# Order of the first four queries' rope, and of block 0's scores, on the way into an attention loop

### What is the reference?

```python
q = (query @ Wq).reshape(nb, q_len, H, D).transpose(0, 2, 1, 3)
k = (key @ Wk).reshape(nb, q_len, KVH, D).transpose(0, 2, 1, 3)
v = (value @ Wv).reshape(nb, q_len, KVH, D).transpose(0, 2, 1, 3)
q = q * cos + _rotate_half(q) * sin
k = k * cos + _rotate_half(k) * sin
...
scores = jnp.einsum('bhqd,bhkd->bhqk', q, k) / jnp.sqrt(jnp.float32(D))
scores = jnp.where(mask == 0, jnp.float32(-1000000000.0), scores)
attn = jax.nn.softmax(scores, axis=-1)
x = jnp.einsum('bhqk,bhkd->bhqd', attn, v)
x = x.transpose(0, 2, 1, 3).reshape(nb, q_len, H * D)
return x @ Wo
```

### What was edited?

The c22 tile of cycle 0, of the second half, was the third query to be roped; it goes behind the two c21 tiles, so the first half's four queries are the first four of the rope. In cycle 2 the pieces of the weights are made in the order W0, W1, W3, W2 (`PLACES` tells the waits of it). Block 0's scores go out ahead of cycle 2's second product (`m2(2, 0)`) and wait for four roped queries in place of five. On ScalarE block 0's exponentials and the softening (`first_soften`, the division by the sums) come ahead of copies of cycle 2 and one swap, and the rounding of the fourth output weight goes behind block 1's exponentials. VectorE's and GpSimd's lists follow.

```diff
 B11, B21, T3, B22, T1, T2, T4 = range(7)
 PIECES = 4
 W0, W3, W1, W2 = range(PIECES)
+PLACES = {2: (W0, W1, W3, W2)}
 U_V = 0
 U_K = U_V + KB * B
...
             return {0: 1, 1: 0}.get(p, p)
+        def place(piece, p, g):
+            first = isinstance(g, int) and g == 0
+            return PLACES.get(p, (W0, W3, W1, W2)).index(piece) if first else piece
         def pair_of(p):
             return early_pair[p] if p < PAIR else ring_a
...
                 if p == PAIR:
                     sp.wait_ge(k_lo, KV)
                 elif p > PAIR:
-                    sp.wait_ge(a_lo, PIECES * (p - 1) + W3 + 1 + g * (PIECES * PAIR))
+                    sp.wait_ge(a_lo, PIECES * (p - 1) + place(W3, p - 1, g) + 1 + g * (PIECES * PAIR))
                 for i in range(RA):
                     row = (group * GH + r + 2 * i) * P
                     sp.dma_start(pair_of(p)[:, i, :], wq[bass.ds(g * (GH * P) + row, P), :]).then_inc(
...
             def lo_w(piece, p, g):
                 hi, lo = w_hi[p % PAIR], w_lo[p % PAIR]
-                pool.wait_ge(a_hi, PIECES * nth(p) + piece + 1 + g * (PIECES * PAIR))
+                pool.wait_ge(a_hi, PIECES * nth(p) + place(piece, p, g) + 1 + g * (PIECES * PAIR))
                 if piece == W0:
                     dst, src, top = lo[:, A11:A12 + 1], chunks(pair_of(p)[:, 0, :]), hi[:, A11:A12 + 1]
                 elif piece == W3:
...
             rotate((KK, 0, 0), 0)
             rotate((KK + 1, 0, 0), 0)
             lo_w(W0, 2, 0)
+            lo_w(W1, 2, 0)
             lo_v(0, 0)
-            rotate((KK + 2, 0, 0), 1)
+            rotate((KK + 2, 0, 0), 0)
             rotate((KK + 3, 0, 0), 0)
-            rotate((KK + 4, 0, 0), 0)
             lo_w(W3, 2, 0)
-            lo_w(W1, 2, 0)
+            lo_w(W2, 2, 0)
+            rotate((KK + 4, 0, 0), 1)
             rotate((KK + 5, 0, 0), 1)
-            lo_w(W2, 2, 0)
-            rotate((KK + 6, 0, 0), 1)
             lo_wo(0, 0)
             lo_wo(0, 1)
+            rotate((KK + 6, 0, 0), 1)
             ROPE_HALF = (1, 0, 0, 0, 0, 1, 1, 1)
...
             hi_wo(0, 0)
             hi_wo(0, 1)
             keep_u(0, 0)
-            swap_c22(0, KK + 2, 0)
+            hi_w(W1, 2, 0)
             keep_u(1, 0)
-            swap_c21(0, KK + 3, 0)
+            swap_c21(0, KK + 2, 0)
+            swap_c21(1, KK + 3, 0)
             hi_w(W3, 2, 0)
-            swap_c21(1, KK + 4, 0)
-            hi_w(W1, 2, 0)
             hi_w(W2, 2, 0)
-            swap_c12(0, KK + 5, 0)
+            swap_c22(0, KK + 4, 0)
             keep_s(2, 0)
             hi_wo(0, 2)
-            swap_c22(1, KK + 6, 0)
-            hi_wo(0, 3)
-            keep_t(2, 0)
+            swap_c12(0, KK + 5, 0)
             def first_soften(p):
...
                 last.then_inc(soft_done, 1)
             exps(0, 1, True)
+            keep_t(2, 0)
+            first_soften(0)
+            swap_c22(1, KK + 6, 0)
             keep_u(2, 0)
             hi_w(W0, 3, 0)
-            first_soften(0)
             exps(1, 2, True)
+            hi_wo(0, 3)
             def step(g, b, first=False, lead=True, last=False):
                 n = b + g * B
...
             rope_query(None, 1, KK + 1, 0, 0, 1)
             stored(1)
             make_c22(0, 0)
-            rope_query(hold[:, 1, :], 2, KK + 2, 0, 1, 0)
             stored(3)
             make_c22(1, 0)
-            rope_query(None, 2, KK + 2, 0, 1, 1)
-            rope_query(bank_a[:, :], 2, KK + 3, 0, 0, 0)
-            rope_query(outp0[:, :], 3, KK + 4, 0, 0, 0)
+            rope_query(bank_a[:, :], 2, KK + 2, 0, 0, 0)
+            rope_query(outp0[:, :], 3, KK + 3, 0, 0, 0)
+            rope_query(None, 2, KK + 2, 0, 0, 1)
+            rope_query(None, 3, KK + 3, 0, 0, 1)
             stored(2)
             make_c12(0, 0)
-            rope_query(None, 2, KK + 3, 0, 0, 1)
-            rope_query(None, 3, KK + 4, 0, 0, 1)
             make_c12(1, 0, KK + 2)
-            rope_query(hold[:, 2, :], 0, KK + 5, 0, 1, 0)
+            rope_query(hold[:, 1, :], 2, KK + 4, 0, 1, 0)
             mask_scores(0, 0, 1)
             row_max(0, 1, True)
+            rope_query(None, 2, KK + 4, 0, 1, 1)
             make_c11(2, 0, KK + 1)
-            rope_query(None, 0, KK + 5, 0, 1, 1)
+            rope_query(hold[:, 2, :], 0, KK + 5, 0, 1, 0)
+            invert_sums(0, 1, True)
             mask_scores(1, 1, 2)
             row_max(1, 2, True)
-            invert_sums(0, 1, True)
+            rope_query(None, 0, KK + 5, 0, 1, 1)
             rope_query(hold[:, 3, :], 3, KK + 6, 0, 1, 0)
+            invert_sums(1, 2, True)
             rope_query(None, 3, KK + 6, 0, 1, 1)
-            invert_sums(1, 2, True)
             def first_wo(h):
...
                 return last
             def wait_piece(piece, p, g):
-                pe.wait_ge(a_lo, PIECES * nth(p) + piece + 1 + g * (PIECES * PAIR))
+                pe.wait_ge(a_lo, PIECES * nth(p) + place(piece, p, g) + 1 + g * (PIECES * PAIR))
             def m1(p, g, free):
...
             m4(1, 0)
             m3(0, 0)
             m3(1, 0)
-            m1(2, 0, U_K + KK + 4)
+            m1(2, 0, U_K + KK + 3)
+            pe.wait_ge(rope_done, KK + GH)
+            scores(0, 0, True)
             m2(2, 0)
-            pe.wait_ge(rope_done, KK + GH + 1)
-            scores(0, 0, True)
             m6(2, 0)
             scores(1, 0, True)
             m7(2, 0)
...
             pe.wait_ge(c11_done, PAIR)
             pe.wait_ge(c12_done, PAIR)
             pe.wait_ge(c22_done, PAIR)
-            pe.wait_ge(proj_free, U_K + KK + 5)
+            pe.wait_ge(proj_free, U_K + KK + 4)
             for b in range(B):
                 step(0, b, first=True)
             with pe.Fori(1, KV - 2) as g:
```

### Where does the old version spend its time?

How to read it: one execution, slowest core, us unless ns; L and a number is a source line. 1 busy time by engine, 2 the same in 40 slices (tenths; PEclk the granted TensorE clock), 3 DMA queues, 4 the chain that set the end, 5 groups by cost and what they waited for, 6 DMA issues and landing times.

```text
span 583.2 us, 10605 instructions
## 1 busy us (share of the span) xinstructions
PE 576.2 (99%) x2991; PEld 488.6 (84%) x2991; DVE 471.7 (81%) x764; ACT 406.3 (70%) x1078; POOL 430.8 (74%) x404
## 2 busy tenths in 40 slices
PE   9999999999999999999999999999999999999997
PEld 7788888877888888888888888888888888888885
DVE  5779797699797779877987798779877986797986
ACT  6377654797777767767776777777776776586655
POOL 5577699698986878688868886788678865446554
PEclk9999999999999999999999999999999999999999
DMA  8953526113301310131113110211122011100012
GB/s 278 367 166 97 169 90 216 38 37 103 97 19 56 91 55 20 54 90 54 32 40 90 54 54 20 88 54 54 36 72 69 3 57 54 36 20 0 19 38 90
DMA packets 30831, 44.85 MB, mean 77 GB/s; under 512 B 3024, under 2 KB 11600, under 8 KB 30800
## 3 DMA queue, kind: packets, MB, share of 16 engines
q1 hardware_dynamic: 30112, 43.56, 23.7%
q0 software_dynamic: 256, 0.52, 0.2%
q10 hardware_dynamic: 432, 0.40, 0.2%
HBM read 34.51 MB, written 9.96 MB: 76 GB/s over the span
## 4 chain that ended last, share of the span: by engine, by line
PE 92%; DVE 3%; issue 2%; ACT 2%; POOL 1%; DVEq 0%; ACTq 0%
PE score L1885 9%; PE outp L1909 9%; PE outp L1913 9%; PE outp L1917 8%; PE bank_a L1760 5%; PE bank_a L1762 5%; PE bank_a L1761 5%; PE probT L1964 4%; PE attnT L1746 2%; PE attnT L1747 2%; PE attnT L1748 2%; PE bank_c L1762 2%; PE bank_c L1760 2%; PE bank_c L1761 2%; PE bank_a L1746 1%
## 5 line engine op out<-in xcount | busy, mean ns | idle before, releaser
L543 POOL TENSOR_TENSOR rot<-rot,sinT 128x512 f32<-128x512 f32 x75 | 102.9, 1372 | 45.1 <-ACT rot L827 45.0
L1005 ACT ACTIVATE probs<-score,negmax 128x128 f32<-128x128 f32 x256 | 90.5, 366 | 28.6 <-DVE negmax L1415 28.6
L661 POOL TENSOR_TENSOR probs<-probs,rsum 128x512 f32<-128x512 f32 x62 | 67.1, 1083 | 44.2 <-DVE rsum L1421 44.2
L1909 PE MATMUL outp<-wo_hi,oT_hi 128*128 128x512 f32 x240 | 95.0, 398 | 0.2 <-DVE wo_lo L1482 0.2
L1913 PE MATMUL outp<-wo_lo,oT_hi 128*128 128x512 f32 x240 | 93.5, 391 | 0.3 <-POOL wo_lo L548 0.3
L1917 PE MATMUL outp<-wo_hi,oT_lo 128*128 128x512 f32 x240 | 83.4, 390 | 0.0
L1428 DVE TENSOR_TENSOR resid<-resid,outp 128x512 f32<-128x512 f32 x60 | 41.0, 684 | 48.8 <-PE outp L1917 46.9
L1885 PEld LDWEIGHTS score<-kT,qT 128*128 128x128 f32 x512 | 66.9, 191 | 4.9
L1257 DVE TENSOR_TENSOR qT<-qT,rot 128x512 f32<-128x512 f32 x57 | 68.5, 1205 | 2.9 <-POOL rot L543 0.5
L1132 ACT ACTIVATE oT_hi<-attnT 128x512 fp32r<-128x512 f32 x64 | 38.0, 594 | 43.1 <-PE attnT L1748 41.9
L1014 ACT ACTIVATE pT_hi<-probT 128x512 fp32r<-128x512 f32 x64 | 38.4, 599 | 42.5 <-PE probT L1964 41.9
(11 more groups left out here) (361 smaller groups left out, 1532.0 us busy)
## 6 DMA issues: line engine op xcount, KB each, us to landing
ring_b<-in_wo SPq DMA_DIRECT2D x32, 256.0 KB, 2.9
ring_a<-in_wq SPq DMA_DIRECT2D x28, 256.0 KB, 2.8
v_dram<-v_stage SPq DMA_DIRECT2D x16, 256.0 KB, 4.5
v_raw<-v_dram SPq DMA_DIRECT2D x16, 256.0 KB, 2.6
k_dram<-k_stage SPq DMA_DIRECT2D x14, 256.0 KB, 2.1
kT<-k_dram SPq DMA_DIRECT2D x14, 256.0 KB, 2.9
ctx_in<-in_ctx SPq DMA_DIRECT2D x8, 256.0 KB, 6.8
ring_b<-in_wv SPq DMA_DIRECT2D x8, 256.0 KB, 7.7
```

What stands on the lines that cost most here:

```text
L543: pool.tensor_tensor(rot_of(k0), rot_of(k0), sinT[:, half * W:(half + 1) * W], ALU.mult).then_inc(sin_done, 1)
L661: pool.tensor_tensor(probs[:, p], probs[:, p], rsum[:, p, :].unsqueeze(2).broadcast_to([P, GH, S]), ALU.mult).then_inc(soft_done, 1)
L1005: last = act.activation(probs[:, p, h, :], heads(score[p][:, :])[:, h, :], ACT.Exp, bias=negmax[:, p, h:h + 1], accum_out=sums[:, p, h:h + 1])
L1909: pe.matmul(ps[:, :], oT_hi[:, cols], wo_hi[:, h, :], start=h == 0, stop=False)
```

### What were the times without the change?

| | |
|---|---|
| median of 3 runs | 585.05 us (585.02 to 585.27) |
| the profiled execution's own time | 585.23 us |
| its span | 583.2 us |
| TensorE matmul busy | 576.2 us (99%) |
| VectorE busy | 471.7 us (81%) |
| GpSimd busy | 430.8 us (74%) |
| ScalarE busy | 406.3 us (70%) |
| TensorE's granted clock | 9 tenths or more in all 40 slices |

### Faster or slower?

Change in run time: +0.63%.

The changed kernel takes 588.67 us (median of 6 runs, 588.58 to 589.18), the kernel before 585.14 us beside it (6 runs, 584.67 to 585.49). The ratio is 1.0063, with a 95% interval of 1.0053 to 1.0074: slower by 3.5 us, where 0.9 had been forecast and 587.1 was the upper end of the range. The profiled execution took 588.70 us, its span is 586.7.

The account below looks back on a forecast made before the run. TensorE was taken as nearly full, its one sizeable wait (0.78 us, first value product) set by ScalarE's rounding. Terms +1.27, -1.1 and +0.7 us summed to +0.9 us, giving 585.9 us, range 584.2 to 587.1 us.

Parts of the forecast that it names:

- That the wait for block 0's low probabilities sets the first value product, and that ScalarE's rounding sets that wait: TensorE idles 0.78 us before the first value product at 130.41, set by ScalarE's in-order rounding of transposed probabilities at 128.81.
- That the shift of the rounding reaches TensorE whole: The +0.9 us at ScalarE's rounding was to reach TensorE in full, since the value product waits for it.
- One more swap in ScalarE's crowded stretch, +1.27 us: A swap of halves, two 0.63 us instructions at 111.23, moves into ScalarE's stretch beginning at 118.60: about +1.27 us.
- The stretch begins 1.1 us earlier: Roping the four first-half queries first frees a rotation buffer near 117.5, so ScalarE's crowded stretch begins earlier: -1.1 us.
- Idle inside the stretch 1.1 us: ScalarE's idle in the stretch was to grow from 0.41 to 1.1 us, above all for the reciprocal: +0.7 us.
- That the products and the loop behind stay as they are: The products, their number and the loop behind were to stay unchanged.
- The way to the other side: Block 0's softmax, begun about 1.4 us earlier, clears the transposes' short wait and TensorE's 0.78 us: 583.9 us.

### Why was the prediction wrong?

The main cause: on ScalarE, whose list is worked in order, block 0's exponentials and softening (the division by the sums) were put ahead of work that was ready, and the two results of VectorE that they need, the row maximum and the reciprocal of the sums, came late for them. ScalarE stood still for 1.66 and 1.37 us, and all that followed in its list, the rounding of block 0's transposed probabilities at the end, slid back. Put into the kernel before by itself, that order of ScalarE's list (with one sine product of GpSimd's that goes with it) took the time from 585.07 to 587.97 us, 2.90 us where the whole change took 3.53, and 587.48 in the one execution whose mean clock was 1.000; put back in the changed kernel, it gave 586.24, so 2.43 came back; moving one swap of 1.28 us into the second idle time gave 587.21. The numbers are not parts of a sum, as each change moves the other waits.

By the steps of the prediction, where the stretch is ScalarE's work from the swap that the freed rotation buffer releases to block 0's rounding:

- That the wait for block 0's low probabilities sets the first value product, and that ScalarE's rounding sets that wait: right in the main. The rounding came 3.70 us later (131.91, and 0.60 for the head start with which that execution reached these products, against 128.81), the value product 4.08. The rest is VectorE's own list: before, it started the low part 0.25 us after the rounding was done (129.42 and 129.67), in the changed kernel 0.64 us after (132.52 and 133.16), behind a reciprocal for block 1, an addition and a block sum.
- That the shift of the rounding reaches TensorE whole: borne out. The second value product, block 1's, came 4.20 us later, the end of the profiled execution 4.1 with the same head start; the medians differ by 3.5. The traces of the other kernels, each with its own head start counted, say more than the step did: with ScalarE's list put back the first value product was 2.07 us later than before, the second only 1.45, as much as the rounding (1.45); with the rope's new order alone they were 2.04, 0.89 and 0.84. So the second value product moved with ScalarE's list, and part of the wait for the first was made up behind it.
- One more swap in ScalarE's crowded stretch, +1.27 us: right (117.68 to 118.96 in the trace after). With the rope's new order alone, the scores' place as before and ScalarE's list nearly so, the kernel took 586.41 us against 585.28, and the stretch was 1.15 us longer.
- The stretch begins 1.1 us earlier: mis-sized. It began 0.32 us earlier (117.68 and 0.60 against 118.60): the two additions, the first of which frees the rotation buffer, took 2.42 us together.
- Idle inside the stretch 1.1 us: this is the step that failed. It was 3.03 us, against 0.41 before, so the term was +2.6 and not +0.7. With these numbers the prediction's own sum is 1.27 - 0.32 + 2.62 = 3.57 us, against 3.70 measured at the rounding. The idle had been looked for above all at the reciprocal; there it was 1.37 us, and the larger part, 1.66, was for the row maximum, for which ScalarE was ready at 121.39 and which VectorE had done only at 123.02. The kind of wait was right; its size was an estimate that put no price on VectorE's ropes.
- That the products and the loop behind stay as they are: almost. The granted clock fell to half for some 3 us behind the long wait, and six products and a block's scores took 1.6 us more there. Little of it reached the end: the second value product started at 144.43, and VectorE had its input ready only at 143.87, so at most 0.56 us counts. The execution with that fall took 588.70 us, the five whose records show a mean clock of 1.000 took 588.58 to 589.18.
- The way to the other side, an early softmax that clears the 0.78 us: it did not begin early (the exponentials at 123.05, and 0.60, against 123.35). Where VectorE did take block 0's mask and maximum first, they began at 121.63 and ScalarE's rounding came 2.8 us earlier than in the changed kernel, each with its head start, but VectorE, with its ropes put off, started the low part only at 131.60. That kernel took 585.63 us in its profiled execution and 587.33 in the median, neither below the kernel before.

Those prices account for VectorE's lateness, as far as these rows go. The one cosine product that the prediction quoted took 0.69 us, with one input in PSUM. The two cosine products and the addition that stand here ahead of ScalarE's two waits read both inputs from SBUF and took 1.83 (119.86), 1.67 (122.94) and 1.16 us (125.12), all while GpSimd was at work; an addition of the same form took 0.68 (127.61) while GpSimd stood still. Such prices stood in the trace of the kernel before as well, 1.18 and 1.62 us at 120.17 and 125.62. The first stands ahead of block 0's mask, the other two ahead of the reciprocal. So block 0's row maximum was done, with the head start, 0.79 us later than before (122.83), although the scores went out 0.84 us earlier. At 0.68 us the first of the three would have had the row maximum done 1.15 us earlier and left 0.5 of the 1.66 us: an estimate from these rows, as no run changed that price alone. With cycle 2's second product put back ahead of the scores the first took 0.68 us and the addition 1.32, and ScalarE stood for 0.86 and 1.01 us.

The cosine product at 119.86 began 0.03 us behind a sine product of GpSimd's that ran from 119.83 for 1.30 us; less that time it is 0.56 us long. With cycle 2's second product ahead of the scores the same cosine product came at 120.78 and took 0.68 us, and GpSimd's two sine products took 3.06 us in place of 2.66 (1.30 and 1.36), the first of them 1.82. The Trainium skill, in "SBUF — State Buffer", section "SBUF: two separate sides", has a lock behind this: a VectorE instruction with two SBUF inputs and a GpSimd instruction that reads SBUF take a shared pair of ports for a whole instruction, and the later one waits. The trace agrees, 1.83 us with and 0.68 without such a wait.

That ScalarE cannot pass over a waiting entry is also what the Trainium skill states, in "TensorE: Matmul & The Clock Gate", the table at its head: ScalarE's queue is a strict FIFO. The trace agrees: the fourth weight's rounding, which ran at 121.68 with ScalarE's list put back, stood until 131.39 behind the two waits and the work put ahead of it.

What stays open is small. Cycle 2's second product put back ahead of the scores gave 588.13 us, 0.5 less than the changed kernel; with ScalarE's list put back as well it gave 586.41 against 586.24, of which the runs whose clock stayed up took 585.80. So the early scores seem to cost 0.4 to 0.5 us, but no run settles it. How the rope's order makes up the rest, by the swap or by its followers on VectorE, was not tried apart; with that order alone, ScalarE's rounding was done at 129.98 and VectorE started the low part 1.46 us later.

### What carries over to other kernels?

On an engine that works in order, an urgent entry may go forward only as far as its input is ready; put ahead of ready work it makes the engine stand, and the entry at the end of the list pays. So a reordering is priced by the time at which the other engine delivers, and that by rows of the same form of operands at the same load: VectorE's additions here, with both inputs in SBUF, cost 0.68 us while GpSimd stood and 1.67 beside its work. A short idle time that a trace shows can be filled with one ready entry from behind it: moving one swap gave 1.46 us. And a wait of TensorE is not yet a loss: the kernel with the longest wait for the first value product, 2.84 us, took 585.63 us in the execution that shows it, the changed kernel with 2.54 us took 588.70.

### What did the runs show of the hardware?

TensorE's granted clock can fall to half shortly after a short stop, and need not. In the changed kernel's trace the engine stood for 1.53 us, worked from 125.19 with 0.27 us of idle, stood for 2.54 us, started again at 133.89 at a granted clock of 1.00, and from 135 to 138 was granted 0.50, the lower of its two levels (1.2 GHz); by 139 it was back at 1.00. That execution's mean clock is 0.996; the five others of the same kernel show 1.000. The kernel whose VectorE took block 0's softmax first stood for 2.84 us, and its profiled execution shows 1.00 from 130 to 140 (585.63 us), while its four others, at mean clocks of 0.994 to 0.996, took 586.92 to 588.33. So the stop's own length does not tell whether it comes.

What a fall costs is less where TensorE would have waited anyway. In the changed kernel the six products and the scores behind the stop took 1.6 us more, of which at most 0.56 could reach the second value product. With the rope's new order alone the four executions with a mean clock of 0.996 took 1.3 to 1.6 us more than the median of the six others; no trace shows a fall in them, so that it is what they lost is not shown.
